# The first FFN product of the rows' first half against the second weight block, by seven products instead of eight

## The chip, the cores and the metric

One Trainium2 chip, eight cores. Each core runs the same program on one of eight batch entries; the cores do not talk to each other. The metric is the device time in microseconds (us) of the slowest core, median over runs. Lower is better.

## The reference, cut to what matters

Two layers of a transformer-like block run over x of shape 2048 x 1024 per core. The change lies in the feed-forward part of the second layer:

```
Wq1 = quantize(W1)      # values -1, 0, 1; W1 is 4096 x 1024
Wq2 = quantize(W2)      # values -1, 0, 1; W2 is 1024 x 4096
h   = relu(xn @ Wq1.T + b1)
out = h @ Wq2.T + b2
x   = x + attention(xn) + out
```

`quantize(W)` is `clip(round(W / (mean(|W|) + 1e-5)), -1, 1)`. `xn` is the layer norm of the 2048 rows.

## The kernel before, in words

**Stages.** The work ends with eight feed-forward stages, e1 to e8 after the variables in the code. The 2048 rows of a core are cut into two halves p (0 and 1) of 1024 rows, and the 4096 hidden features into two blocks b (0 and 1) of 2048. `ffn1(p, b)` makes h for one half and one block (1024 x 1024 times 1024 x 2048), and `ffn2(p, b)` multiplies it by the matching half of W2 and adds into the residual rows. The order is e1 = ffn1(0, 0), e2 = ffn2(0, 0), e3 = ffn1_plain(0, 1), e4 = ffn2(0, 1), e5 = ffn1(1, 1), e6 = ffn2(1, 1), e7 = ffn1(1, 0), e8 = ffn2(1, 0). The text calls them stages 1 to 8.

**Seven products.** A matrix product of 2 x 2 blocks can be had with seven block products instead of eight (Strassen's scheme in Winograd's form), if sums of blocks are made first and the seven results are added up in a fixed pattern. Stages 1, 5 and 7 do this for `ffn1`, and all `ffn2` stages do it as well. Stage 3 alone is plain. One product here is four matmuls of 128 x 512 with a contraction of 128 each (`product`, L1037). A plain stage has 256 matmuls and a seven-product stage 224.

**ffn1 by seven products.** It runs over n = 0 to 7, 128 hidden features in each half of the block. Each n has three PSUM banks X, Y, Z and seven products. The steps are:

- `p1(n)`: A11 into X, then `keep` (an ACT copy of X to a temporary, L1073), token k1.
- `p2(n)`: A12 into Z, then `plus` on DVE (Z added to the temporary, L1077) and then directly `relu` on ACT (L1047).
- `p5(n)`: S1 into Y, then `keep`, token ky. `p6(n)`: S2 into X, which must wait for k1, then `keep`, token k2.
- `p3(n)`: S4 into Y, which must wait for ky, then `plus`. Its relu is the separate step `r12(n)`.
- `p7(n)`: S3 into X, which must wait for k2, then `plus` (token 22) and directly `relu`.
- `p4(n)`: A22 into X, which must wait for token 22, then `relu` straight from PSUM.

Here A11, A12, A21, A22 are blocks of the quantized W1 and S1, S2, S3, S4 are sums of them. S3 is written over A21. The right-hand operands are four blocks of xn and four sums of them, which `x_sum` (L883) makes; the sums for p = 0 exist since before stage 1.

**Queues.** Every engine has one queue (`Queue`), and its instructions run in the order in which the Python code issues them. An instruction whose token has not come holds up all that is behind it on its engine. That order is written by hand. It is also set by `between(k)` or `side(k)`, a function that each stage calls after each step, and that puts other work into the queues:

- `Units.step` prepares quantized weights. `begin` is an ACT activation over 128 x 1024 (L793) that waits for the unit's load, `end` is a DVE operation (L801), and after it the next load is issued on SP. `lag=1` means that a unit's `end` is issued one step after its `begin`. `w1v` holds the 16 units of W1's second block (in stage 2), `w2v` those of W2's second block (in stage 3). Four stage buffers serve them.
- `Sums.make(n)` makes up to n block sums on DVE (L858). A sum over piece k can be issued only when four more units have ended. `w1s[1]` has 16 sums (S1, S2, S4, S3, four pieces each), `w2s[1]` has 16 (T1, T2, T4, T3).

**ffn2** has 28 products of eight matmuls (1.73 us of TensorE each). Each is added on DVE into the residual (L1204), and a product that goes into the same bank waits for that add. For each u (0 to 3) DVE makes four sums of h (`h_sum`, L1163). The first two products (X1, Z2) of a stage need none of them, the third (Y5) needs the first, and also T1.

Of the kernel before, what the change touches and what calls it, by code (L numbers as in the profile page):

```python
# [18 lines left out]
TS = 512  # L19
# [71 lines left out]
def build_nc():  # L91
# [56 lines left out]
    R8 = [r.ap().bitcast(FP8) for r in R]  # L148
# [18 lines left out]
    pb = []  # L167
# [53 lines left out]
    freed, take = ps_ring()  # L221
# [19 lines left out]
    def xn(dc, t0, n):  # L241
        a = dc * CH + PAD + t0
        return XN[:, a:a + n]
# [599 lines left out]
    class Sums:  # L843
# [18 lines left out]
        def at(self, name, k):  # L862
# [2 lines left out]
            return q_done[self.u0 + 4 * k + 3]  # L865

    w1s = [Sums(w1_rule, w1_piece, 0, ("S1 S2 S4 S3".split(),)),
           Sums(w1_rule, w1_piece, 32, ("S1 S2 S4".split(), ["S3"]))]
    w2s = [Sums(w2_rule, w2_piece, 16, ("T1 T2 T4 T3".split(),)),
           Sums(w2_rule, w2_piece, 48, ("T1 T2 T4 T3".split(),))]  # L870

# [157 lines left out]
    def product(b, pairs, start, stop, *after):  # L1029

        n = len(pairs)
        tok = None
        for k, (lhs, rhs, *toks) in enumerate(pairs):
            if k == 0:
                toks = toks + list(after) + ([freed[b]] if start else [])
            fn = (lambda t, lhs=lhs, rhs=rhs, f=(start and k == 0), l=(k == n - 1):
                  t.matmul(pb[b][:, :], lhs, rhs, start=f, stop=l, skip_group_check=not (start and stop)))  # L1037
            if k == n - 1:
                tok = pe.do(fn, *toks)
            else:  # L1040
                pe.quiet(fn, *toks)
        return tok
# [3 lines left out]
    def relu(b, f, th, src, *after):  # L1046
        t = act.do(lambda s: s.activation(Hv[:, f, 512 * th:512 * th + 512], src, AF.Relu, scale=QUN ** -2,  # L1047
                                          bias=b1h[:, 16 * b + f:16 * b + f + 1]), t_b1h, *after)
        h_tok[f, th] = t
        return t  # L1050

    def ffn1_plain(p, b, w1t, between):
        for f in range(16):
            for th in range(2):
                bk = take()
                prs = []
                for dc in range(8):
                    lhs = R8[5][:, 8192 * (f // 8) + 1024 * dc + 128 * (f % 8):
                                8192 * (f // 8) + 1024 * dc + 128 * (f % 8) + 128]
                    prs.append((lhs, xn(dc, TS * (2 * p + th), TS), w1t("A11", dc % 4)))  # L1060
                tok = product(bk, prs, True, True)
                freed[bk] = relu(b, f, th, pb[bk][:, :], tok)
            between(f)
        return tok

    def ffn1(p, b, w1t, between):

        def mm(bk, name, n, rhs, start, stop, *after):
            return product(bk, [(w1_piece(name, k)[:, 128 * n:128 * n + 128], rhs[:, k, :], w1t(name, k))
                                for k in range(4)], start, stop, *after)  # L1070

        def keep(n, i, bk, tok):
            return act.do(lambda s: s.copy(tmp[n % 2][i], pb[bk][:, :]), tok, tmp_free[n % 2][i])  # L1073

        def plus(n, i, bk, tok, kept):
            o = tmp[n % 2][i]
            return dve.do(lambda v: v.tensor_tensor(o, pb[bk][:, :], o, ALU.add), tok, kept)  # L1077

        def xs(n):
            return Xs[:, n - 1]  # L1080

        bank, tk = {}, {}

        def p1(n):
            bank[n] = X, Y, Z = take(), take(), take()
            tk["k1", n] = keep(n, 0, X, mm(X, "A11", n, x_blk(p, 0, 0), True, False))

        def p7(n):
            X, i = bank[n][0], n % 2
            t = mm(X, "S3", n, xs(3), False, False, tk["k2", n], xs_tok[p, 3])  # L1090
            tk["22", n] = plus(n, 2, X, t, tk["ky", n])
            tmp_free[i][2] = relu(b, n + 8, 1, tmp[i][2], tk["22", n])

        def p5(n):
            tk["ky", n] = keep(n, 2, bank[n][1], mm(bank[n][1], "S1", n, xs(1), True, False, xs_tok[p, 1]))

        def p2(n):
            Z, i = bank[n][2], n % 2
            freed[Z] = t = plus(n, 0, Z, mm(Z, "A12", n, x_blk(p, 1, 0), True, True), tk["k1", n])
            tmp_free[i][0] = relu(b, n, 0, tmp[i][0], t)  # L1100

        def p4(n):
            X = bank[n][0]
            t = mm(X, "A22", n, xs(4), False, True, tk["22", n], xs_tok[p, 4])
            freed[X] = relu(b, n + 8, 0, pb[X][:, :], t)
            return t

        def p6(n):
            X = bank[n][0]
            tk["k2", n] = keep(n, 1, X, mm(X, "S2", n, xs(2), False, False, tk["k1", n], xs_tok[p, 2]))  # L1110

        def p3(n):
            Y = bank[n][1]
            freed[Y] = tk["12", n] = plus(n, 1, Y, mm(Y, "S4", n, x_blk(p, 1, 1), False, True, tk["ky", n]),
                                          tk["k2", n])

        def r12(n):
            tmp_free[n % 2][1] = relu(b, n, 1, tmp[n % 2][1], tk["12", n])

        for n in range(7):  # L1120
            p1(n)
            if n:
                r12(n - 1)
                p7(n - 1)
            between(2 * n)
            p5(n)
            p2(n)
            if n:
                p4(n - 1)
            between(2 * n + 1)  # L1130
            p6(n)
            p3(n)
        p1(7)
        r12(6)
        p7(6)
        between(14)
        p5(7)
        p6(7)
        p4(6)
        between(15)  # L1140
        p2(7)
        p7(7)
        between(16)
        p3(7)
        r12(7)
        between(17)
        return p4(7)
# [75 lines left out]
    def side(n):  # L1223
        if n >= 3:
            w2s[0].make(1)
# [9 lines left out]
    def side(n):  # L1235
        if n < 24 and n % 3 < 2:
            w1v.step(1, e1, ss_tok[0], lag=1)
            if n % 3 == 0:
                stash_store(2 + n // 3 // 4, n // 3 % 4, w2s[0].tok["T3", 3])
        if n == 24:  # L1240
            w1v.end(0, e1, ss_tok[0])
    e2 = ffn2(0, 0, w2s[0].at, False, side)
    w2v.load(4)


    def side(f):
        w1s[1].make(2 if f < 4 else 1, e1, ss_tok[1])
        if f < 11:
            w2v.step(2 - f % 2, e2, ss_tok[2], lag=1)
        if f == 11:  # L1250
            w2v.end(0, e2, ss_tok[2])
        if f < 4:
            x_sum(1, f + 1, e1)
        w2s[1].make(2, e2, ss_tok[2], ss_tok[3])
    w1s[1].todo, s3 = w1s[1].todo[:12], w1s[1].todo[12:]
    e3 = ffn1_plain(0, 1, w1s[1].at, side)
    w2s[1].make(16, e2, ss_tok[2], ss_tok[3])
    w1s[1].todo += s3

    def side(n):  # L1260
        if n >= 4:
            w1s[1].make(1, e3)
        if n in (7, 13, 20):
            c = 8 + 2 * (7, 13, 20).index(n)
            res_load(c)
            res_load(c + 1)
# [110 lines left out]
```

How the kernel before makes its waits and increments, by code:

```python
    def emit(self, eng):  # L56
        seen = {}
        for after, fn, sem, inc in self.prog:
            for tok in after:
                if tok is None:
                    continue
                s, v = tok
                if seen.get(s.name, 0) < v:
                    seen[s.name] = v
                    eng.wait_ge(s, v)
            inst = fn(eng)
            if inst is not None and inc:
                inst.then_inc(sem, inc)
```

## Time and profile before

| | |
|---|---|
| median of 3 runs | 982.5 us (980.26 to 982.51) |
| span of the profiled execution, slowest core | 976.9 us (cores 971.7 to 976.9) |
| granted TensorE clock, all cores | 1.000 |
| TensorE matmul busy | 951.2 us, 97% of the span |
| DVE, ACT busy | 525.5 us (54%), 423.8 us (43%) |

The span runs from the first to the last instruction of one profiled execution. What lies around it is not recorded for that execution by itself; the median of the runs stands 5.6 us above the span. Busy times of TensorE are modelled, and consecutive matmuls overlap in the record: one takes 379 ns by its row, but they start 216 ns apart. The same holds for short operations on the other engines, which overlap by about 0.1 us.

### The profile page before, as it was taken

How to read it: one execution, taken by the hardware profiler on the slowest of the kernel's cores; microseconds unless marked ns; L12 is line 12 of the kernel's file. 1: busy time of each engine (PE TensorE's matmuls, PEld its weight loads, DVE VectorE, ACT ScalarE, POOL GpSimd, SP SyncE). 2: the span in 40 equal slices, each digit the busy share in tenths (PEclk: the TensorE clock that was granted, in tenths of full speed). 3: DMA queues.
4: the chain of work that ended last, by engine and by line, in shares of the span. 5: the costliest groups of instructions: out<-in, count | busy, mean ns of one | idle time of the engine just before them, and what ended most of it. 6: DMA issues, size and time to landing. Idle time of an engine off the chain costs nothing.

```text
span 976.9 us, 13376 instructions; the slowest of 8 cores (971.7 to 976.9 us)
## 1 busy us (share of the span) xinstructions
PE 951.2 (97%) x4560; PEld 435.9 (45%) x4560; DVE 525.5 (54%) x793; ACT 423.8 (43%) x681; POOL 113.2 (12%) x99
## 2 busy tenths in 40 slices
PE   4799999999999999999999999999999999999998
PEld 1345444434454445444444444444444444444443
DVE  0479105664234514463569867786987433643364
ACT  0556433423666674435326326634670066006600
POOL 3110000015300610170132000000000000000000
PEclk9999999999999999999999999999999999999999
DMA  9899914128989888335783429296423410404022
GB/s 134 185 227 232 161 41 134 48 57 257 218 238 301 220 265 255 97 94 168 187 253 97 163 101 333 80 252 212 162 92 120 177 49 2 150 3 149 1 87 87
DMA packets 63157, 148.63 MB, mean 152 GB/s; under 512 B 21970, under 2 KB 22354, under 8 KB 63090
## 3 DMA queue, kind: packets, MB, share of 16 engines
q1 hardware_dynamic: 51538, 118.25, 40.4%
q0 software_dynamic: 11264, 29.43, 13.5%
q8 instruction: 38, 0.62, 0.3%
q14 instruction: 29, 0.24, 0.1%
q10 hardware_dynamic: 288, 0.10, 0.0%
HBM read 132.09 MB, written 24.12 MB: 160 GB/s over the span
## 4 chain that ended last, share of the span: by engine, by line
PE 85%; DMA 7%; DVE 4%; issue 2%; ACT 1%; POOL 1%; SPq 0%; DVEq 0%; ACTq 0%; POOLq 0%
PE pb L1037 37%; PE pb L234 35%; PE pb L685 11%; DMA R<-WoT 2%; DMA R<-kern 2%; DMA XR<-x 1%; DMA R<-W1T 1%; POOL R L82 1%; PE pb L312 1%; ACT R L345 1%; DVE R L537 1%; DVE xnat L301 0%; PE pb L544 0%; DVE R L538 0%; DVE P L1077 0%
## 5 line engine op out<-in xcount | busy, mean ns | idle before, releaser
L1037 PE MATMUL pb<-XN,R 128*128 128x512 bf16 x544 | 125.9, 379 | 0.0
L234 PE MATMUL pb<-R,XN 128*128 128x512 bf16 (+3 forms) x576 | 118.9, 361 | 0.7 <-ACT R L350 0.5
L1204 DVE TENSOR_TENSOR R<-pb,R 128x512 f32<-128x512 f32 x112 | 77.2, 691 | 62.2 <-PE pb L1037 61.8
L1073 ACT COPY P<-pb 128x512 f32<-128x512 f32 x72 | 41.2, 577 | 140.8 <-PE pb L1037 140.8
L1037 PE MATMUL pb<-XR,R 128*128 128x512 bf16 x384 | 91.2, 379 | 0.8 <-ACT P L1073 0.3
L1077 DVE TENSOR_TENSOR P<-pb,P 128x512 f32<-128x512 f32 x72 | 49.8, 692 | 75.9 <-PE pb L1037 43.1
L1037 PE MATMUL pb<-R,V 128*128 128x512 fp8e4 x384 | 88.2, 379 | 0.0
L1037 PEld LDWEIGHTS pb<-XN,R 128*128 128x128 fp8e4 x544 | 53.2, 98 | 64.2
L858 DVE TENSOR_TENSOR R<-R 128x1024 fp8e4<-128x1024 fp8e4 x64 | 79.1, 1251 | 1.6
L234 PEld LDWEIGHTS pb<-R,XN 128*128 128x128 bf16 x576 | 53.9, 98 | 58.3 <-issue 4.4
L793 ACT ACTIVATE R<-R,col 128x1024 f32<-128x1024 f32 x48 | 58.8, 1243 | 38.7 <-DMA R<-W1T 30.0
L591 ACT ACTIVATE R<-R 128x1024 f32<-128x1024 f32 x64 | 67.2, 1051 | 17.5 <-DMA R<-W1T 12.3
L234 PE MATMUL pb<-R 128*128 128x512 bf16 x320 | 69.6, 379 | 0.8 <-ACT R L345 0.8
L1047 ACT ACTIVATE V<-P,smallS 128x512 bf16<-128x512 f32 x72 | 52.0, 722 | 28.4 <-DVE P L1077 27.7
L685 PE MATMUL pb<-V,P 128*128 128x512 bf16 x272 | 63.9, 379 | 0.0
L685 PE MATMUL pb<-R,XN 128*128 128x512 bf16 x256 | 60.5, 379 | 0.0
L234 PE MATMUL pb<-XN 128*128 128x512 bf16 (+3 forms) x320 | 59.5, 347 | 0.0
L234 PE MATMUL pb<-V,P 128*128 128x512 bf16 x272 | 59.4, 379 | 0.0
L1037 PE MATMUL pb<-R,P 128*128 128x512 fp8e4 x256 | 58.2, 379 | 0.8 <-DVE R L1204 0.8
L1037 PE MATMUL pb<-R,xnat 128*128 128x512 fp8e4 x256 | 57.9, 379 | 0.6 <-DVE R L1204 0.4
L1037 PEld LDWEIGHTS pb<-XR,R 128*128 128x128 fp8e4 x384 | 37.3, 98 | 47.0 <-issue 3.0
L1037 PEld LDWEIGHTS pb<-R,V 128*128 128x128 bf16 x384 | 37.5, 98 | 45.4 <-issue 0.4
(112 smaller groups left out, 1096.0 us busy)
## 6 DMA issues: line engine op xcount, KB each, us to landing
R<-W1T SPq DMA_DIRECT2D x56, 512.0 KB, 6.9
R<-W2T SPq DMA_DIRECT2D x56, 512.0 KB, 5.6
XR<-x SPq DMA_DIRECT2D x16, 512.0 KB, 8.6
R<-x POOLq DMA_DIRECT2D x16, 512.0 KB, 11.2
res_d<-R POOLq DMA_DIRECT2D x16, 512.0 KB, 7.9
R<-res_d SPq DMA_DIRECT2D x16, 512.0 KB, 4.8
out<-R SPq DMA_DIRECT2D x32, 256.0 KB, 2.1
R<-kern SPq DMA_DIRECT2D x4, 1024.0 KB, 11.7
```

Source lines behind the costliest of these rows:

```text
L82: q.prog.append((after, lambda e: e.dma_start(dst, src, **kw), self.sem, 16))
L234: t.matmul(o, lhs, rhs, start=f, stop=l))
L312: fn = (lambda p, dc=dc: p.transpose(pbB[b][:, dc * 128:(dc + 1) * 128], o[:, dc * 128:(dc + 1) * 128], ident[:, :]))
L591: st_used[k] = act.do(lambda s, k=k, u=u: s.activation(st_slot[k], st_slot[k], AF.Abs, accum_out=wsum[:, u:u + 1]), st_land[u], t_ldb[2])
L685: t.matmul(pb[bs[hf]][:, :], lhs, rhs, start=f, stop=l))
L793: t = act.do(lambda s: s.activation(src, src, AF.Relu, bias=c_q, scale=rq[:, u // 16 % 2:u // 16 % 2 + 1]), q_tok[u], t_thr[0])
L858: v.tensor_tensor(o, x, y, ALU.add if op == "+" else ALU.subtract, saturate=False),
L1037: t.matmul(pb[b][:, :], lhs, rhs, start=f, stop=l, skip_group_check=not (start and stop)))
L1047: t = act.do(lambda s: s.activation(Hv[:, f, 512 * th:512 * th + 512], src, AF.Relu, scale=QUN ** -2, bias=b1h[:, 16 * b + f:16 * b + f + ...
L1073: return act.do(lambda s: s.copy(tmp[n % 2][i], pb[bk][:, :]), tok, tmp_free[n % 2][i])
L1077: return dve.do(lambda v: v.tensor_tensor(o, pb[bk][:, :], o, ALU.add), tok, kept)
L1204: t = dve.do(lambda v, y=y, bk=bk: v.tensor_tensor(y, pb[bk][:, :], y, ALU.add), tok, y_done.get((c, hf), r_tok[c]))
```

## The change

Stage 3 becomes `ffn1(0, 1)` with a new flag `late=True`, and `ffn1_plain` goes. With `late`, the first two n are issued in an order of their own. W1's block sums for the second block move: eight (S1, S2) are issued in stage 2, in its `side`, and the other eight (S4, S3) behind the last add of stage 2, before stage 3. Before, S1, S2 and S4 were issued in stage 3 and S3 in stage 4. The sums of xn for the second half (`x_sum(1, ...)`) move from stage 3 to stage 4. The units of W2's second block stay in stage 3, one per `between` from the third call on (two at the calls 6 and 12), with one block sum of W2 per call.

```diff
     w1s = [Sums(w1_rule, w1_piece, 0, ("S1 S2 S4 S3".split(),)),
-           Sums(w1_rule, w1_piece, 32, ("S1 S2 S4".split(), ["S3"]))]
+           Sums(w1_rule, w1_piece, 32, ("S1 S2".split(), ["S4"], ["S3"]))]
...
-    def ffn1(p, b, w1t, between):
+    def ffn1(p, b, w1t, between, late=False):
...
-        for n in range(7):
+        if late:
+            p1(0)
+            p2(0)
+            p1(1)
+            between(0)
+            p2(1)
+            p5(0)
+            p6(0)
+            between(1)
+            p5(1)
+            p3(0)
+            r12(0)
+            p6(1)
+            between(2)
+            p7(0)
+            p3(1)
+            r12(1)
+            p7(1)
+            between(3)
+            p4(0)
+        for n in range(2 if late else 0, 7):
             p1(n)
-            if n:
+            if late and n == 2:
+                p4(1)
+            elif n:
                 r12(n - 1)
                 p7(n - 1)
             between(2 * n)
             p5(n)
             p2(n)
-            if n:
+            if n and not (late and n == 2):
                 p4(n - 1)
...
+        if n % 3 == 2 or n >= 24:
+            w1s[1].make(1, e1, ss_tok[1])
+    front, w1s[1].todo = w1s[1].todo[8:], w1s[1].todo[:8]
     e2 = ffn2(0, 0, w2s[0].at, False, side)
+    w1s[1].make(16, e1, ss_tok[1])
+    w1s[1].todo = front
+    w1s[1].make(8, e1, ss_tok[1])
     w2v.load(4)
...
-    def side(f):
-        w1s[1].make(2 if f < 4 else 1, e1, ss_tok[1])
-        if f < 11:
-            w2v.step(2 - f % 2, e2, ss_tok[2], lag=1)
-        if f == 11:
+    def side(n):
+        if n >= 2:
+            w2v.step(2 if n in (6, 12) else 1, e2, ss_tok[2], lag=1)
+            w2s[1].make(1, e2, ss_tok[2], ss_tok[3])
+        if n == 17:
             w2v.end(0, e2, ss_tok[2])
-        if f < 4:
-            x_sum(1, f + 1, e1)
-        w2s[1].make(2, e2, ss_tok[2], ss_tok[3])
-    w1s[1].todo, s3 = w1s[1].todo[:12], w1s[1].todo[12:]
-    e3 = ffn1_plain(0, 1, w1s[1].at, side)
+    e3 = ffn1(0, 1, w1s[1].at, side, late=True)
     w2s[1].make(16, e2, ss_tok[2], ss_tok[3])
-    w1s[1].todo += s3
 
     def side(n):
-        if n >= 4:
-            w1s[1].make(1, e3)
+        if n in (4, 7, 10, 13):
+            x_sum(1, (4, 7, 10, 13).index(n) + 1, e3)
```

## Rows read from the trace of the kernel before

**Rows 1.** The page: busy us, share of the span and instructions of each engine.

```profile
PE 951.2 (97%) x4560; PEld 435.9 (45%) x4560; DVE 525.5 (54%) x793; ACT 423.8 (43%) x681; POOL 113.2 (12%) x99
```

**Rows 2.** Stages 1 to 4: length, busy PE, PEld, DVE, ACT, POOL; clock, DMA share, GB/s.

```profile
576.10:625.25 49.15, 48.70 (x225) 21.78 (x224) 34.63 (x41) 32.53 (x54) 0.53 (x1) 1.00 0.62 214
625.25:675.58 50.33, 48.99 (x226) 21.65 (x224) 37.76 (x61) 20.64 (x18) 0.00 (x0) 1.00 0.81 239
675.58:730.83 55.25, 55.25 (x257) 25.05 (x256) 48.42 (x50) 37.82 (x47) 0.00 (x0) 1.00 0.34 117
730.83:779.33 48.50, 48.50 (x226) 21.77 (x224) 31.75 (x47) 0.69 (x1) 0.00 (x0) 1.00 0.40 141
```

**Rows 3.** Groups by line and form from 500 us on: busy us, mean ns, idle before.

```profile
L858 DVE TENSOR_TENSOR R<-R 128x1024 fp8e4<-128x1024 fp8e4 x64 | 79.1, 1251 | 1.6
L1204 DVE TENSOR_TENSOR R<-pb,R 128x512 f32<-128x512 f32 x112 | 77.2, 691 | 62.2 <-PE pb L1037 61.8
...
L1047 ACT ACTIVATE V<-P,smallS 128x512 bf16<-128x512 f32 x72 | 52.0, 722 | 28.4 <-DVE P L1077 27.7
L1077 DVE TENSOR_TENSOR P<-pb,P 128x512 f32<-128x512 f32 x72 | 49.8, 692 | 75.9 <-PE pb L1037 43.1 <-ACT P L1073 32.8
L1073 ACT COPY P<-pb 128x512 f32<-128x512 f32 x72 | 41.2, 577 | 140.8 <-PE pb L1037 140.8
L793 ACT ACTIVATE R<-R,col 128x1024 f32<-128x1024 f32 x32 | 39.2, 1245 | 16.7 <-DMA R<-W2T 8.4 <-DMA R<-W1T 8.1
...
L1047 ACT ACTIVATE V<-pb,smallS 128x512 bf16<-128x512 f32 x56 | 36.7, 677 | 15.4 <-PE pb L1037 15.1
...
L801 DVE TENSOR_SCALAR R<-R 128x1024 fp8e4<-128x1024 f32 x32 | 21.7, 687 | 1.1 <-ACT R L793 1.0
```

**Rows 4.** TensorE in order of time: start us, us, operation, count, [idle before].

```profile
581.78 1.89 PE L1037 MATMUL pb<-XR,R 128*128 128x512 bf16 x8 [0.30 <-ACT P L1073]
...
593.86 1.89 PE L1037 MATMUL pb<-XR,R 128*128 128x512 bf16 x8
...
630.91 1.89 PE L1037 MATMUL pb<-R,P 128*128 128x512 fp8e4 x8 [0.32 <-DVE R L1204]
...
675.58 55.42 PE L1037 MATMUL pb<-XN,R 128*128 128x512 bf16 x256
```

**Rows 5.** DVE in order of time, stages 1 and 2 (columns as in 4).

```profile
577.01 2.54 DVE L858 TENSOR_TENSOR R<-R 128x1024 fp8e4<-128x1024 fp8e4 x2
...
579.55 0.68 DVE L1077 TENSOR_TENSOR P<-pb,P 128x512 f32<-128x512 f32 x1
...
595.00 0.69 DVE L1077 TENSOR_TENSOR P<-pb,P 128x512 f32<-128x512 f32 x1 [0.89 <-PE pb L1037]
...
664.30 0.69 DVE L801 TENSOR_SCALAR R<-MC 128x1024 fp8e4<-128x1024 f32 x1 [2.14 <-ACT MC L793]
...
675.85 0.69 DVE L1204 TENSOR_TENSOR R<-pb,R 128x512 f32<-128x512 f32 x1 [0.96 <-PE pb L1037]
```

**Rows 6.** ACT in order of time, stage 1 and the start of stage 3 (columns as in 4).

```profile
580.33 0.72 ACT L1047 ACTIVATE V<-P,smallS 128x512 bf16<-128x512 f32 x1 [1.64 <-DVE P L1077]
580.96 1.19 ACT L1073 COPY P<-pb 128x512 f32<-128x512 f32 x2
...
592.73 0.57 ACT L1073 COPY P<-pb 128x512 f32<-128x512 f32 x1
...
595.78 0.72 ACT L1047 ACTIVATE V<-P,smallS 128x512 bf16<-128x512 f32 x1 [0.40 <-DVE P L1077]
...
679.88 1.23 ACT L793 ACTIVATE MC<-MC,col 128x1024 f32<-128x1024 f32 x1
681.01 1.23 ACT L793 ACTIVATE b2r<-b2r,col 128x1024 f32<-128x1024 f32 x1
```

**Rows 7.** TensorE in order of time at the kernel's start, with forms.

```profile
9.21 6.32 PE L358 MATMUL pb<-R 128*128 128x512 bf16 x16 [9.21 <-DMA R<-WoT]
...
32.54 1.89 PE L358 MATMUL pb<-R 128*128 128x512 bf16 x8 [1.99 <-DMA R<-WoT]
```

More of the change, by code:

```diff
@@ L1050, in relu @@
         return t
[L1052 to L1064, printed above, removed]
-    def ffn1(p, b, w1t, between):
+    def ffn1(p, b, w1t, between, late=False):
         def mm(bk, name, n, rhs, start, stop, *after):
```

## The prediction

> **What bounds the kernel now.** I read the page first: TensorE is busy 97% of the span [rows 1], so at first sight each matmul taken away is time gained. Then I cut the trace into stages [rows 2]. The reader should see that stage 3 is the only one without any wait (55.25 us for 256 matmuls, 0.216 us each [rows 4]), while DVE is busy 48.4 us of it and ACT 37.8. Stage 1, which already has seven products, is done in 49.15 us, but ACT is busy only 32.5 us there. Its ACT carries no weight units. So I next read prices by form [rows 3] and the order of the queues in stage 1 [rows 4 to 6], because the new stage 3 is stage 1 plus what DVE and ACT now do in stage 3.
>
> **Prices used.** One product of four matmuls takes 0.863 us (4 x 0.216). On ACT and DVE operations that follow one another start about 0.09 us closer than they last: 580.33 to 580.96 is 0.63 for a 0.72 row, 679.88 to 681.01 is 1.13 for 1.23 [rows 6]. With that, from [rows 3]: `keep` 0.49, `relu` from SBUF 0.63, from PSUM 0.57, `begin` 1.13 to 1.15 (I take 1.13), `plus`, residual add, `h_sum` and `end` 0.60 each, a block sum 1.16. Latencies, start to start: `keep` to the product behind it 0.82 (580.96 to 581.78), product to `plus` 1.14 (593.86 to 595.00), `plus` to `relu` 0.78 (595.00 to 595.78), `plus` to the product behind it 0.84, which is one `plus` and 0.15 [rows 4 to 6].
>
> **Removed.** 32 matmuls less, 32 x 0.216 = 6.9 us, all on the path, because stage 3 has no wait now.
>
> **Stage 2, eight sums added.** DVE is busy 37.8 of 50.3 us [rows 2]; 8 x 1.16 = 9.3 makes 47. S1 and S2 can be made only as units end, so they fall at the steps 8, 11, 14, 17, 20, 23, 24, 25, each before an add for which a bank waits. An add may be some 0.9 us late (a product of 1.73 less the 0.84). In most places that covers the sum. Near 664 us it doesn't: DVE has just lost 2.14 us waiting for ACT [rows 5], and the next adds come 1.1 us later. Bounds: nothing, if the 3 us that DVE idles at the end absorb it, and 3 us. I take 1.2.
>
> **Start of stage 3.** S4 and S3 stand behind the last add (675.85, so DVE goes on at 676.45 [rows 5]). Eight sums at 1.16 end at 685.75. Behind them in DVE's queue stands the `plus` of p2(0), and on ACT its `relu` stands ahead of k1(1), ky(0) and everything else. So ACT does k1(0) and then waits: `relu` 686.5, k1(1) 687.15, second `relu` 687.65, ky(0) 688.3. TensorE has six more products to do after p1(0) and comes to p3(0) at 675.58 + 7 x 0.863 = 681.6; p3(0) must wait for ky(0), so it starts at 688.3 + 0.82 = 689.1. Stall: **7.5 us**. Stage 1 shows the same in small: two sums there (577.01, 2.54 us) push the first `plus` to 579.55, `relu` and copies follow to 580.96, and TensorE loses 0.30 us waiting for ACT [rows 4 to 6]. With the late order's longer head start, eight sums instead of two are still far too many. S4 and S3 themselves are on time at that point (S4 by 681.1).
>
> **Clock.** TensorE stands idle 9.21 us at the kernel's start, and its first 16 matmuls take 6.32 us where 16 at full pace take 15 x 0.216 + 0.38 = 3.62: 2.7 us more. After idle times up to 1.99 us there is no such loss, 8 take 1.89 [rows 7]. Both ends are bounds, 0 and 2.7. An idle of 7.5 is nearer to 9.21, so I add 2.5 (ACT, queued up, absorbs a little). The granted clock reads 1.00 in all stages [rows 2].
>
> **Middle of stage 3.** Per n, ACT has three copies, three `relu` from SBUF, one from PSUM and now two `begin`: 1.47 + 1.89 + 0.57 + 2.26 = 6.2 us, against 7 x 0.863 = 6.04 on TensorE. Worse, there is a closed chain: k2(n), 0.82, p7(n), 1.14, `plus`, 0.78, `relu`; then ACT in its order `relu` 0.63, `begin` 1.13, ky 0.49, `relu` 0.63, `relu` 0.57, `begin` 1.13, k2(n+1): 2.74 + 4.58 = 7.32 us. Without `begin` it is 5.06, which is why stage 1 never feels it (k2 at 592.73, that `relu` at 595.78 [rows 6]). Queue from p3(0): r12(0) at 689.1 + 1.14 + 0.78 = 691.0, then 10.3 us of ACT work (three copies, five `relu` from SBUF and two from PSUM, four `begin`) to k2(2) at 701.3. Four turns to k2(6), two of them with a third `begin`: 4 x 7.32 + 2.26 = 31.5, so 732.8. From there to the end of the last product: 7.1 us to the last p7's `plus`, 0.84, 0.86: 8.8, so 741.6. The stage now ends at 730.83: **+10.8 us**, which holds the 6.9 gained and the 7.5 lost; if only TensorE counted after p3(0), the 49 products left would end at 731.4. Other load on DVE (2 `end`, 2 sums, 3 `plus` per n: 5.3 us) fits under 7.3. Loads too: a buffer is used again four units later, some 12 us here.
>
> **Stage 4.** Four pieces of T1 to T3 can't be issued before the last unit ends, in call 17, so they stand on DVE ahead of the first `h_sum`. After the last p7's `plus` (7.1 after k2(6)) DVE has a sum, `plus`, a sum, an `end`, four sums: 0.6 + 1.16 + 0.6 + 1.16 + 0.6 + 4.64 = 8.8, so `h_sum` at 15.9 and Y5 at 16.75. TensorE is there at 8.8 + 3.45 = 12.25. Stall 4.5, and 0.7 more where X6 waits for X1's add, which stands behind four `h_sum` (stage 2 has lost 0.32 so [rows 4]): **5.2 us**. This idle lies nearer to 1.99 than to 9.21, so no clock loss. The `x_sum` moved here (four of 1.2 us) replace four sums of 1.16 in a stage with 16 us of free DVE [rows 2]: nothing; if they fell on late adds, up to 1 us. Stages 5 to 8 get the same data: nothing.
>
> **Sum.** 1.2 + 10.8 + 2.5 + 5.2 = 19.7 us. Against the profiled span: 976.9 to 996.6. The median of the runs lies 5.6 above that span, so **1002 us**.
>
> **A rule that speaks against the change.** The Trainium skill, TensorE: Matmul & The Clock Gate, section "Why this matters for your kernels", tells authors to leave no longer idle gaps between bursts of matmuls, or the clock falls back to half. For the first gap that is what [rows 7] make likely. By its wording the second gap (4.5 us) is one as well, which is the first rival below.
>
> **Rivals.**
> *Both gaps cost clock.* For it: 4.5 us is more than any idle time before which full pace is seen. Against: nearer to 1.99 than to 9.21. It adds 2.7: 1005.
> *ACT doesn't pace the stage.* The stalls of both ends stay, but TensorE runs through the middle, because ACT's waits and `begin` overlap better than the chain says. For it: total ACT work, 50 us, is near TensorE's 48.4. Against: the chain has no slack in it that I can find. Then 0.9 (stage 3, with a short wait at the end) + 2.5 + 4.2 + 1.2 = 8.8, so 991.
> *The late order covers the burst: faster.* TensorE has 6 us of products before p3(0). If the first `plus` reached DVE before S4 and S3, or these took under 1.8 us together (0.23 each), p3(0) would start on time; that is the point of decision. Then 1.2 - 6.9 = -5.7 and the ends covered too: 977. Against it: the queue order in the code, and 1251 ns for a sum [rows 3].
> *The removed matmuls are only exchanged for waits (no change).* A head stall of 6 us and nothing else: 982.
>
> **How the numbers follow.** Chances: my sum 0.50 (997 to 1006), both gaps 0.12, ACT not pacing, alone or in part, 0.26 (985 to 997), faster 0.08, no change 0.04. The range for 8 in 10 takes in ACT's rival and the clock's, less its outermost part: 987 to 1008. My likeliest case alone: 997 to 1006. No change means within 0.3% (2.9 us), about what a measurement of this kernel can tell. Slower 0.88, same 0.04, faster 0.08.
>
> **What would show it.** In the profile after: a hole of 7 us on TensorE some 6 us into stage 3, released by ACT (a copy, L1073); on DVE eight L858 in a row before it; matmuls of over 379 ns behind it. Short holes of 1 to 2 us per n later, released by copies, and a stage 3 of about 68 us. A hole of 4 to 5 us on TensorE 3.5 us into stage 4, released by DVE's `h_sum` (L1163), behind four L858. Stage 2 between 50 and 53 us. I am wrong if DVE doesn't run the eight sums in one block, or if TensorE has no holes between n = 3 and 6.

## The result, and the profile after

The changed kernel takes 1005.1 us (median of 4 runs, 1002.9 to 1006.9) against 982.5. The ratio to the kernel before is 1.0245, with a 95% interval of 1.0223 to 1.0267, so 24 us slower. The ratio is taken over the fast executions alone; the two medians lie 22.6 us apart. The profiled execution took 1006.9 us, 2 us more than its span of 1004.9.

The page's first row, as [rows 1]: TensorE is busy 95% instead of 97%, with 32 matmuls fewer and yet 3.7 us more busy time.

```profile
PE 954.9 (95%) x4528; PEld 433.5 (43%) x4528; DVE 538.8 (54%) x817; ACT 436.6 (43%) x705; POOL 113.3 (11%) x99
```

The stages by themselves, as in [rows 2]: first stages 2, 3 and 4, then four stretches inside them. The column after the engines is the granted TensorE clock.

```profile
626.81:679.51 52.70, 49.36 (x225) 21.39 (x224) 46.47 (x69) 20.71 (x18) 0.00 (x0) 1.00 0.82 229
679.51:752.61 73.10, 56.47 (x226) 22.72 (x225) 47.08 (x58) 50.40 (x70) 0.00 (x0) 0.88 0.27 87
752.61:807.57 54.96, 50.41 (x226) 22.21 (x224) 39.68 (x55) 1.30 (x2) 0.00 (x0) 0.97 0.37 125
```

```profile
693.60:700.10 6.50, 6.43 (x17) 2.45 (x18) 1.38 (x2) 3.60 (x6) 0.00 (x0) 0.54 0.01 3
...
718.80:723.50 4.70, 4.65 (x14) 1.83 (x15) 3.47 (x5) 3.44 (x5) 0.00 (x0) 0.64 0.39 137
...
743.70:748.90 5.20, 5.19 (x17) 2.05 (x18) 3.79 (x6) 3.74 (x6) 0.00 (x0) 0.67 0.00 0
...
760.90:766.20 5.30, 5.26 (x17) 2.12 (x18) 4.47 (x7) 0.00 (x0) 0.00 (x0) 0.68 0.13 49
```

This is core 3, the slowest. Its stage 2 has later loads than most cores (the last `begin` comes 46.9 us into the stage, on core 1 42.4), so the table below gives the median of the eight cores. A stage is counted from its first matmul to the next stage's first. The numbered names are the experiments, explained further down.

| kernel | stage 2 | stage 3 | stage 4 | ratio to before |
|---|---|---|---|---|
| before | 49.1 | 55.2 | 48.5 | |
| predicted | 50.3 | 68.6 | 53.7 | 1.020 |
| changed | 49.9 | 71.8 | 55.0 | 1.0245 |
| 1 no begin (work left out) | 49.4 | 61.0 | 55.3 | 1.0132 |
| 2 begin behind p6 | 49.5 | 65.7 | 54.7 | 1.0180 |
| 3 S3 behind plus | 49.4 | 66.7 | 55.0 | 1.0188 |
| 4 begin on GpSimd | 49.6 | 74.3 | 55.1 | 1.0282 |
| 5 no tail sums (left out) | 49.4 | 71.9 | 49.7 | 1.0190 |
| 6 no stage-2 sums (left out) | 49.1 | 71.4 | 55.0 | 1.0243 |
| 7 three moves | 49.4 | 61.9 | 52.1 | 1.0142 |
| 10 all left out | 49.1 | 50.9 | 49.7 | 0.9968 |
| 11 moves with plain | 49.4 | 55.2 | 48.4 | 1.0004 |

Stages 2 to 4 grow by 0.8 + 16.6 + 6.5 = 23.9 us, which is the whole loss. Where it lies inside them, TensorE shows in order of time (start us, us, operation, count, and in brackets the idle time before it with what ended it). Shown are the starts of stage 3 and 4 and the holes.

```profile
679.51 3.62 PE L1037 MATMUL pb<-XN,R 128*128 128x512 bf16 x16
682.97 2.75 PE L1037 MATMUL pb<-XR,R 128*128 128x512 bf16 x12
693.67 1.87 PE L1037 MATMUL pb<-XN,R 128*128 128x512 bf16 x4 [7.95 <-ACT P L1059]
695.33 3.62 PE L1037 MATMUL pb<-XR,R 128*128 128x512 bf16 x8
698.74 1.46 PE L1037 MATMUL pb<-XN,R 128*128 128x512 bf16 x4
...
707.19 1.89 PE L1037 MATMUL pb<-XN,R 128*128 128x512 bf16 x8 [0.78 <-ACT P L1059]
...
718.85 2.40 PE L1037 MATMUL pb<-XR,R 128*128 128x512 bf16 x8 [2.04 <-ACT P L1059]
...
734.27 1.89 PE L1037 MATMUL pb<-XR,R 128*128 128x512 bf16 x8 [1.02 <-ACT P L1059]
...
743.71 5.30 PE L1037 MATMUL pb<-XR,R 128*128 128x512 bf16 x16 [2.04 <-ACT P L1059]
...
755.21 2.32 PE L1037 MATMUL pb<-R,V 128*128 128x512 fp8e4 x10 [1.15 <-DVE R L801]
760.94 5.30 PE L1037 MATMUL pb<-R,P 128*128 128x512 fp8e4 x16 [3.41 <-DVE P L1171]
```

Seven products run, then TensorE stands for 7.95 us until an ACT copy (L1059, `keep`) releases p3(0). After that, holes return in every turn, released by `keep` (one of 0.15 us at the end by DVE). In stage 4 there are two, released by DVE. Behind four holes matmuls are slow. From 743.71 and 760.94 on, 16 take 5.30 us, where 16 at full pace take 3.6. Behind 693.67 it is worse: from 695.33 to 698.74 eight start 0.43 us apart instead of 0.216.

DVE over the same time shows the burst of eight sums with the first two `plus` (L1063) behind it, and the four sums between stage 3 and the first `h_sum` (L1171). The row at 689.47 answers to 579.55 in [rows 5], where two sums stood ahead:

```profile
680.39 9.16 DVE L858 TENSOR_TENSOR R<-R 128x1024 fp8e4<-128x1024 fp8e4 x8
689.47 0.68 DVE L1063 TENSOR_TENSOR P<-pb,P 128x512 f32<-128x512 f32 x1
691.54 0.69 DVE L1063 TENSOR_TENSOR P<-pb,P 128x512 f32<-128x512 f32 x1 [1.39 <-ACT P L1059]
...
755.17 5.02 DVE L858 TENSOR_TENSOR R<-R 128x1024 fp8e4<-128x1024 fp8e4 x4
760.11 0.68 DVE L1171 TENSOR_TENSOR P<-V 128x1024 bf16<-128x1024 bf16 x1
```

ACT at the start, and then one turn of the chain (copies of k2 and k1 at 726.26, the same pair again at 733.55):

```profile
690.25 0.72 ACT L1047 ACTIVATE V<-P,smallS 128x512 bf16<-128x512 f32 x1 [8.98 <-DVE P L1063]
690.88 0.57 ACT L1059 COPY P<-pb 128x512 f32<-128x512 f32 x1
...
692.96 1.54 ACT L1059 COPY P<-pb 128x512 f32<-128x512 f32 x3
...
726.26 1.22 ACT L1059 COPY P<-pb 128x512 f32<-128x512 f32 x2
727.72 0.72 ACT L1047 ACTIVATE V<-P,smallS 128x512 bf16<-128x512 f32 x1 [0.24 <-DVE P L1063]
728.89 0.72 ACT L1047 ACTIVATE V<-P,smallS 128x512 bf16<-128x512 f32 x1 [0.45 <-DVE P L1063]
729.52 1.23 ACT L793 ACTIVATE b2r<-b2r,col 128x1024 f32<-128x1024 f32 x1
730.65 0.56 ACT L1059 COPY P<-pb 128x512 f32<-128x512 f32 x1
731.22 0.72 ACT L1047 ACTIVATE V<-P,smallS 128x512 bf16<-128x512 f32 x1
731.85 0.67 ACT L1047 ACTIVATE V<-pb,smallS 128x512 bf16<-128x512 f32 x1
732.42 1.23 ACT L793 ACTIVATE R<-R,col 128x1024 f32<-128x1024 f32 x1
733.55 1.06 ACT L1059 COPY P<-pb 128x512 f32<-128x512 f32 x2
```

The turn is 7.29 us (726.26 to 733.55), with two `begin` (L793) in it, and ACT waits only 0.24 (ahead of 727.72) and 0.45 us in it.

### The profile page after: what moved, and what is told of

The parts are those of the page before. It is cut to its first block, busy times and chain, and to the rows that moved or that the text cites. A ratio compares the mean times of both kernels' runs of the same rounds, so it can differ in the third digit from the quotient of the medians.

```text
span 1004.9 us, 13440 instructions; the slowest of 8 cores (997.2 to 1004.9 us)
## 1 busy us (share of the span) xinstructions
PE 954.9 (95%) x4528; PEld 433.5 (43%) x4528; DVE 538.8 (54%) x817; ACT 436.6 (43%) x705; POOL 113.3 (11%) x99
## 4 chain that ended last, share of the span: by engine, by line
PE 80%; DMA 7%; DVE 5%; ACT 3%; issue 3%; POOL 1%; SPq 0%; DVEq 0%; ACTq 0%; POOLq 0%
PE pb L234 37%; PE pb L1037 31%; PE pb L685 11%; DMA XR<-x 2%; DMA R<-WoT 2%; DMA R<-W1T 2%; DVE R L858 2%; DMA P<-Wd 1%; ACT R L793 1%; DVE P L1063 1%; POOL R L82 1%; ACT P L1059 1%; DVE xnat L301 1%; DVE R L1212 0%; ACT V L1047 0%
## 5 line engine op out<-in xcount | busy, mean ns | idle before, releaser
L1037 PE MATMUL pb<-XR,R 128*128 128x512 bf16 x512 | 125.7, 389 | 6.6 <-ACT P L1059 6.0
L1059 ACT COPY P<-pb 128x512 f32<-128x512 f32 x96 | 54.4, 577 | 151.1 <-PE pb L1037 151.0
L1063 DVE TENSOR_TENSOR P<-pb,P 128x512 f32<-128x512 f32 x96 | 66.3, 691 | 97.1 <-PE pb L1037 54.3
L1037 PE MATMUL pb<-XN,R 128*128 128x512 bf16 x384 | 96.0, 385 | 10.8 <-ACT P L1059 10.8
L1047 ACT ACTIVATE V<-P,smallS 128x512 bf16<-128x512 f32 x96 | 69.3, 722 | 50.7 <-DVE P L1063 50.1
L1037 PEld LDWEIGHTS pb<-XR,R 128*128 128x128 fp8e4 x512 | 50.5, 100 | 72.4 <-issue 17.2
L858 DVE TENSOR_TENSOR R<-R 128x1024 fp8e4<-128x1024 fp8e4 x64 | 79.0, 1248 | 0.9
L793 ACT ACTIVATE R<-R,col 128x1024 f32<-128x1024 f32 x48 | 58.8, 1242 | 43.3 <-DMA R<-W1T 34.9
L591 ACT ACTIVATE R<-R 128x1024 f32<-128x1024 f32 x64 | 67.3, 1052 | 19.7 <-DMA R<-W1T 11.5
L1037 PEld LDWEIGHTS pb<-XN,R 128*128 128x128 fp8e4 x384 | 37.7, 99 | 58.9 <-issue 16.0
```

Of the source, the lines that this page charges most:

```text
L591: st_used[k] = act.do(lambda s, k=k, u=u: s.activation(st_slot[k], st_slot[k], AF.Abs, accum_out=wsum[:, u:u + 1]), st_land[u], t_ldb[2])
L793: t = act.do(lambda s: s.activation(src, src, AF.Relu, bias=c_q, scale=rq[:, u // 16 % 2:u // 16 % 2 + 1]), q_tok[u], t_thr[0])
L858: v.tensor_tensor(o, x, y, ALU.add if op == "+" else ALU.subtract, saturate=False),
```

## The experiments

Kernels run on one chip together share their runs of the kernel before; I compare ratios, and 0.001 of ratio is about 1 us.

**1. No begin.** In `Units.begin`, for the 16 units of W2's second block:

```diff
+            if u >= 48:
+                self.open.append((u, q_tok[u]))
+                return
             t = act.do(lambda s: s.activation(src, src, AF.Relu, ...
```

> The changed kernel, but ACT's step over the 16 units of W2's second block is left out in stage 3 (the values of that block are not what they should be from then on; DVE's step waits for the load itself). Theory (closed chain over ACT): without begin the turn is 5.06 us, below TensorE's 6.04, so all holes on TensorE behind p3(0) go, and the clock falls in the middle with them; the 8 us hole in front of p3(0) stays. Stage 3 falls from 73.1 us to about 59, the run from 1005 to about 991. Rival A (DVE paces the stage with its sums and steps): stage 3 stays above 70, the run above 1002. Rival B (the holes come only from the clock's fall after the first hole): the same, above 1000.

Measured: ratio 1.0132 [1.0112, 1.0153], 11 us less than the changed kernel (14 were expected), and stage 3 at 61.0 (expected 59). TensorE in this kernel, from the first hole on; in all of stage 3 three more holes are left, of 0.57, 0.57 and 0.43 us:

```profile
689.88 1.86 PE L1040 MATMUL pb<-XN,R 128*128 128x512 bf16 x4 [7.95 <-ACT P L1062]
...
710.72 1.89 PE L1040 MATMUL pb<-XR,R 128*128 128x512 bf16 x8 [0.57 <-ACT P L1062]
```

So ACT's `begin` makes nearly all of the holes in the middle; number 10 shows what the three left stand behind. DVE, whose work is the same (46.4 us here, 47.1 in the changed kernel), doesn't pace the stage: rival A is out. The big hole and its clock loss are still there, and the later ones went all the same: rival B is out.

**2. One begin behind p6.** In stage 3's loop:

```diff
+            if late:
+                p6(n)
+                between(2 * n + 1)
+                p3(n)
+                continue
             between(2 * n + 1)
             p6(n)
```

> The changed kernel, with every second between of stage 3 moved from ahead of p6(n) to behind it, so that one begin per n is issued behind k2(n), where ACT waits for p7's plus anyway. Same work. Theory (closed chain): the turn falls from 7.32 to 6.2 us, ACT's pure work: four turns give 4.5 us, and shorter holes leave out some of the clock falls of 2 to 2.5 us each, so 5 to 10 us less: about 997. Rival (ACT's volume alone paces the stage, wherever begin stands): no change, 1005.

Measured: ratio 1.0180 [1.0153, 1.0206], 6.4 us less. The same instructions stand in ACT's queue, one `begin` per n one place later, behind k2. ACT in order of time: the `begin` behind k2(n) of three turns in a row.

```profile
712.07 1.25 ACT L793 ACTIVATE R<-R,col 128x1024 f32<-128x1024 f32 x1
...
718.23 1.25 ACT L793 ACTIVATE MC<-MC,col 128x1024 f32<-128x1024 f32 x1
...
724.41 1.25 ACT L793 ACTIVATE R<-R,col 128x1024 f32<-128x1024 f32 x1
```

The turn is now 6.16 and 6.18 us. With `begin` as before, ACT's volume did not set the time; the place of `begin` in the chain did. Now the turn is as long as ACT's own work for one n, 6.19 us by the prices of the prediction.

**3. S3 behind the first two plus.**

```diff
-    w1s[1].make(8, e1, ss_tok[1])
+    w1s[1].make(4, e1, ss_tok[1])
...
     def side(n):
+        if n == 1:
+            w1s[1].make(4, e1, ss_tok[1])
```

> The changed kernel, with the four S3 sums moved behind the first two plus of stage 3 on DVE (S4's four stay ahead of them). Same work. Theory (the first plus stands behind the burst, and ACT's queue behind that plus): plus of p2(0) starts 4.6 us earlier, the hole ahead of p3(0) shrinks from 7.95 to about 3.3 us, and no clock fall follows it: 4.6 + 2.5 = 7 us less, about 998. Rival A (p3(0) waits for S4 itself): the hole stays at 8 us, 1005. Rival B (the time is only moved on, p7(0) then waits for S3 as long): a new hole of over 3 us ahead of p7(0), 1002 to 1005.

Measured: ratio 1.0188 [1.0166, 1.0210], 5.6 us less. TensorE at p3(0) and behind it, on core 2, the slowest:

```profile
685.25 1.02 PE L1037 MATMUL pb<-XN,R 128*128 128x512 bf16 x4 [3.41 <-ACT P L1059]
...
688.50 0.38 PE L1037 MATMUL pb<-XR,R 128*128 128x512 bf16 x1 [0.72 <-DVE R L858]
...
690.39 1.89 PE L1037 MATMUL pb<-XR,R 128*128 128x512 bf16 x7 [0.65 <-ACT P L1059]
```

The hole at p3(0) shrinks from 7.95 to 3.41 us, as worked out. On core 2 two more follow, of 0.72 (for S3 itself, DVE L858) and 0.65 us, and take 1.4 of the 4.5 back. Core 2 is the exception. On the seven others these two holes don't show, because the matmuls behind the 3.41 us hole are slow and lose 1.7 to 3.1 us. The expectation that no clock fall follows was wrong there, which is why 5.6 us came out and not 7. Rival A is out; rival B holds for that small part.

**4. Begin on GpSimd.** In `Units`, for u >= 48:

```diff
+            if u >= 48:
+                t = pool.do(lambda g: g.tensor_scalar(src, src, rq[:, 1:2], -QUN, ALU.mult, ALU.max),
+                            q_tok[u], t_thr[0])
+                self.open.append((u, t))
+                return
...
+                if u >= 48:
+                    unit_done(u, dve.do(lambda v, dst=dst, src=src: v.tensor_scalar(
+                        dst, src, QUN, -QUN, ALU.min, ALU.max, saturate=False), t, *after))
+                    continue
```

> The changed kernel, with the first step over W2's second block (16 units, stage 3) on GpSimd instead of ACT, as one multiply and a lower bound, and DVE's step as an upper bound. Full work. Theory (closed chain over ACT): as without begin, stage 3 about 59 us and the run about 991, provided that GpSimd takes no more than 3 us for a unit and DVE keeps its durations (sum 1.25, plus 0.69). Rival (DVE and GpSimd disturb one another, or GpSimd is slower than that): DVE's durations rise while GpSimd works, or the last units end late and stage 4 begins with a longer hole; 995 or more.

Measured: ratio 1.0282 [1.0262, 1.0303], slower still. The rival is right in both of its conditions, but stage 4 (55.1 us) does not begin with a longer hole. GpSimd and DVE in order of time:

```profile
719.93 3.69 POOL L794 TENSOR_SCALAR MC<-MC,col 128x1024 f32<-128x1024 f32 x1
```

```profile
720.06 1.53 DVE L807 TENSOR_SCALAR R<-R 128x1024 fp8e4<-128x1024 f32 x1 [0.41 <-POOL R L794]
...
752.44 0.68 DVE L807 TENSOR_SCALAR R<-R 128x1024 fp8e4<-128x1024 f32 x1
```

A unit takes GpSimd 3.69 us and more (two units during the burst take 10.41), ACT 1.23. And DVE's `end` (L807 here) takes mostly 1.4 to 1.5 us while GpSimd works and 0.68 once it is done (752.44). The holes on TensorE become fewer but longer, up to 4.83 us. The first grows to 9.63, because DVE's burst of eight sums takes 10.84 us instead of 9.16 with GpSimd at work.

**5. No tail sums.** 

```diff
     e3 = ffn1(0, 1, w1s[1].at, side, late=True)
-    w2s[1].make(16, e2, ss_tok[2], ss_tok[3])
+    for name, k in w2s[1].todo:
+        assert k == 3
+        w2s[1].tok[name, k] = q_done[63]
+    w2s[1].todo = []
```

> The changed kernel without the last four block sums of W2's second block (the piece k = 3 of T1, T2, T4, T3), which stand on DVE between stage 3 and the first sums of h; the products use what lies there. Theory (DVE's queue at the start of stage 4): the hole of 3.41 us ahead of Y5 goes, and with it the slow matmuls behind it (1.7 us), about 5 us less than the changed kernel: ratio to the kernel before about 1.019 instead of 1.0245. The 1.15 us hole ahead of it, released by DVE's last step over a unit, stays. Rival (Y5 waits for the last relu of stage 3, not for the sums): the hole stays.

Measured: ratio 1.0190 [1.0163, 1.0217], 5.4 us less. Stage 4 is 49.7 us instead of 55.0. The only hole left at its start is the one of 1.15 us.

**6. No stage-2 sums.** 

```diff
-        if n % 3 == 2 or n >= 24:
-            w1s[1].make(1, e1, ss_tok[1])
...
-    w1s[1].make(16, e1, ss_tok[1])
+    for name, k in w1s[1].todo:
+        w1s[1].tok[name, k] = q_done[35 + 4 * k]
```

> The changed kernel without the eight block sums S1 and S2 of W1's second block in stage 2 (the products of stages 3 and 5 use what lies there). Theory (the sums make the adds of stage 2 late): stage 2 goes back from 52.7 to 50.3 us, as before the change, 2.4 us less: ratio about 1.022. Rival (stage 2 is longer because its loads come later, by chance of the run): no change of stage 2. Stages 3 and 4 stay as in the changed kernel.

Measured: ratio 1.0243 [1.0208, 1.0277]. Stage 2's median falls from 49.9 to the 49.1 of before, but it reads 49.4 or 49.5 in six other kernels that have all these sums, so they cost 0.3 us. The 52.7 us that I had read on core 3 were mostly that core's late loads: the rival is right for most of it.

**7. Three moves together.** Edits 2 and 3, and at the end of stage 3:

```diff
-            w2s[1].make(1, e2, ss_tok[2], ss_tok[3])
-        if n == 17:
-            w2v.end(0, e2, ss_tok[2])
+            if n == 16:
+                w2v.end(0, e2, ss_tok[2])
+            w2s[1].make(2 if n >= 13 else 1, e2, ss_tok[2], ss_tok[3])
```

> The changed kernel with three moves at once and no work left out: every second begin of stage 3 behind p6(n); S3's four sums behind the first two plus; the last unit's step one call earlier, with two sums of W2 per call from 13 on, so that fewer sums stand between stage 3 and 4. Theory (three separate waits): the gains add up, 6.4 and 5.6 us as measured for the first two and about 3 for the third, 15 us less: ratio about 1.009, still slower than before by the burst of four sums, ACT's 6.2 us per n against 6.04, and stage 2. Rival (the waits hide one another; what one move frees the next takes): less than 10 us, ratio above 1.014.

Measured: ratio 1.0142 [1.0110, 1.0173], 10 us less (15 were expected). By the medians of the stages the gains nearly add up. In stage 3 it is 6.1 and 5.1 us alone and 9.9 together, and the third move brings 2.9 in stage 4; stages 2 to 4 shrink by 13.3 us in the profiled execution, the fastest of its four. That is the outer end of what the interval of the ratio allows (7 to 13 us), so how much is lost by taking them together stays open. Part of the third gain is taken back at once. TensorE at the end of stage 3 and the start of stage 4:

```profile
736.17 1.02 PE L1037 MATMUL pb<-XR,R 128*128 128x512 bf16 x4 [1.20 <-DVE P L1063]
...
741.42 0.38 PE L1037 MATMUL pb<-R,V 128*128 128x512 fp8e4 x1 [0.99 <-ACT V L1047]
742.90 5.30 PE L1037 MATMUL pb<-R,P 128*128 128x512 fp8e4 x16 [1.10 <-DVE P L1176]
```

The two sums now ahead of the last `plus` delay it, so the last p4 waits 1.20 us and the last `relu` comes late for Z2 (0.99, ACT L1047). The three holes of about 1 us, the last two with a single matmul between them, also cost clock on four cores of eight (5.30 us for 16). The ratio of 1.0142 is at the edge of what the rival said, and its interval reaches to both sides.

**8. Holes in the dense stage of the kernel before.** In `ffn1_plain`, with a further token for each matmul of the product:

```diff
+                if th == 0:
+                    for m in range({2: 2, 4: 5, 7: 8, 10: 12, 12: 3, 13: 3, 14: 3}.get(f, 0)):
+                        hole = act.do(lambda s: s.copy(tmp[0][1], tmp[0][0]), tok, hole)
```

> The kernel before, with holes put into its dense stage 3: ahead of f = 2, 4, 7 and 10 TensorE waits for a chain of 2, 5, 8 and 12 copies on ACT that begins when the product before has ended, and ahead of f = 12, 13 and 14 for three copies each. No work of the kernel is left out. The holes should be about 1.5, 3, 4.5 and 6.5 us, and three of 2 us with 3.5 us of matmuls between them. What I want to see is the granted clock behind each. Theory 1 (the clock falls by the length of one hole alone): none behind 1.5 and 2 us, full fall behind 6.5; the three short holes in a row are like one. Theory 2 (short holes close together count as well): the clock also falls at or behind the second or third of the three.

Holes came out longer than meant, as the copies stood behind other ACT work: 3.27, 5.38, 8.63, 10.31 and three of 2.85 us (the kernel took 1024 us). Lost behind them, as the length of the following group less what it takes at full pace: 3.27 us, nothing on three cores and 1.3 to 1.7 us on five; 5.38 and up, 1.3 to 2.9 us on all eight; the first 2.85, 1.3 to 3.0 on all eight, the second 1.7 on three, the third nothing. No hole was short enough to tell the two theories apart.

**9. Shorter holes.** 

```diff
+                m = {2: 256, 5: 512, 8: 768, 11: 512, 12: 512, 13: 512}.get(f, 0)
+                if th == 0 and m:
+                    hole = pool.do(lambda g, m=m: g.tensor_add(PF[:, 0:m], PF[:, 0:m], PF[:, 1024:1024 + m]), tok)
```

> The kernel before, with holes put into its dense stage 3, now by one add on GpSimd that waits for the product before and that the next product waits for: 256 columns ahead of f = 2, 512 ahead of f = 5, 768 ahead of f = 8, and 512 each ahead of f = 11, 12 and 13, with 3.45 us of matmuls between these. Holes of about 1.3, 1.9, 2.6 and three of 1.9 us. No work of the kernel is left out. The run before with holes by ACT lost clock behind single holes of 3.3 us and up and behind each of two holes of 2.85 us close together. Theory 1 (length of one hole): a single 1.9 us hole costs no clock and neither do the three. Theory 2 (holes close together count together): the single 1.3 and 1.9 cost nothing, behind the second or third of the close ones 16 matmuls take 5.3 instead of 3.6 us, on some cores at least.

Measured once, over the eight cores: nothing lost behind 1.19 and 1.94 us on any core; behind 2.97, 1.3 to 1.7 us on five. The three close ones came out between 1.66 and 2.64 us; on four cores one of them cost 1.4 to 1.7 us, on four none. TensorE of core 2:

```profile
694.71 10.52 PE L1037 MATMUL pb<-XN,R 128*128 128x512 bf16 x48 [1.93 <-ACT R L793]
708.20 11.83 PE L1037 MATMUL pb<-XN,R 128*128 128x512 bf16 x48 [2.97 <-POOL P L1059]
721.95 3.61 PE L1037 MATMUL pb<-XN,R 128*128 128x512 bf16 x16 [1.93 <-POOL P L1059]
727.82 5.30 PE L1037 MATMUL pb<-XN,R 128*128 128x512 bf16 x16 [2.26 <-POOL P L1059]
```

48 matmuls take 10.52 us at full pace and 11.83 behind 2.97 us; 16 take 3.61 behind the 1.93 us hole and 5.30 behind the next, 2.26 us, which begins 3.6 us later. Theory 2 called this, but it doesn't follow: all holes that cost something were longer than 1.94 us, and no single hole between 1.94 and 2.97 us was tried here. Other traces speak both ways. In the changed kernel's stage 2 single holes of 2.23 and 2.83 us (core 6) and 2.88 us (core 4) cost nothing, while 2.04 us with 1.04 us shortly ahead cost 1.7 in stage 3. But the kernel before has five holes of 0.82 to 1.99 us close together at its start, and TensorE keeps its full clock there (slowest core, columns as in [rows 2]):

```profile
15.90:34.40 18.50, 11.29 (x48) 4.25 (x48) 0.18 (x1) 1.33 (x2) 0.00 (x0) 1.00 1.06 184
```

So holes of under 2 us with eight matmuls between them cost nothing, while those of 0.99 and 1.10 us in number 7, with one matmul between them, did on four cores. What decides for holes of 2 to 3 us, which cost on some cores and not on others, stays open.

**10. All left out.** Edits 1 and 5 together, and

```diff
-    w1s[1].make(16, e1, ss_tok[1])
-    w1s[1].todo = front
-    w1s[1].make(8, e1, ss_tok[1])
+    for name, k in w1s[1].todo + front:
+        w1s[1].tok[name, k] = q_done[35 + 4 * k]
```

> The changed kernel with all four things left out that the theory holds against it: ACT's begin over the 16 units of W2's second block, the 16 block sums of W1's second block (stage 2 and the burst), and the last four block sums of W2. The seven products stay. Theory (these four are all that stands between the 32 matmuls and their gain): no hole over 1.2 us on TensorE in stages 2 to 4, stage 3 about 49 us, ratio to the kernel before 0.993 to 0.996. Rival (a cause not named is left): ratio above 1.000.

Measured: ratio 0.9968 [0.9955, 0.9981], 3 us faster than before, just outside the range that I gave. Stage 3 is 50.9 us (expected 49), 4.4 less than before instead of 6.9. Three holes are left in it (0.57, 0.56 and 0.43 us), each of which also loses the 0.16 us by which matmuls overlap: 2.0 of the 2.5 us. They stand behind work of W2's block that was not left out, DVE's `end` and sums. The first of them, on DVE, ACT and TensorE:

```profile
693.68 1.22 DVE L861 TENSOR_TENSOR R<-R 128x1024 fp8e4<-128x1024 fp8e4 x1
694.81 0.69 DVE L1066 TENSOR_TENSOR P<-pb,P 128x512 f32<-128x512 f32 x1
695.60 0.72 ACT L1050 ACTIVATE V<-P,smallS 128x512 bf16<-128x512 f32 x1 [1.74 <-DVE P L1066]
697.51 1.89 PE L1040 MATMUL pb<-XR,R 128*128 128x512 bf16 x8 [0.57 <-ACT P L1062]
```

The `plus` starts behind the sum with no idle time of DVE between them, its `relu` waits 1.74 us for it, and the copy behind that `relu` comes late for TensorE. The third hole ends with a `plus` of DVE, also behind a sum. So the theory's four things were not all. Stage 4 pays 1.2 more. What the seven products bring here, with these four things taken away, is 3 us.

**11. The moves with the plain stage.** Stage 3 is `ffn1_plain` again, the rest is the changed kernel:

```diff
-    e3 = ffn1(0, 1, w1s[1].at, side, late=True)
+    def side(f):
+        if f < 11:
+            w2v.step(2 - f % 2, e2, ss_tok[2], lag=1)
+        if f == 11:
+            w2v.end(0, e2, ss_tok[2])
+        w2s[1].make(2, e2, ss_tok[2], ss_tok[3])
+    e3 = ffn1_plain(0, 1, w1s[1].at, side)
```
 Since S3 is made over A21, the plain stage multiplies by S3 where it should by A21.

> One part of the change alone: the block sums of W1 and the sums of xn at their new places, but stage 3 plain with 256 matmuls, with the units' steps at their old pace. No work left out. Theory (the plain stage waits for nothing that DVE makes, so the burst costs nothing there; only stage 2 pays for its eight sums): stage 3 stays at 55.25 us without holes, stage 2 is 2 to 3 us longer, ratio 1.002 to 1.003. Rival (the moves themselves cost, whatever the form of the stage): holes in stage 3 or 4, ratio above 1.006.

Measured: ratio 1.0004 [0.9993, 1.0015], less than the 1.002 to 1.003 expected. TensorE runs stage 3 in one piece, while DVE makes its burst of eight sums from 674.47 on:

```profile
673.59 55.42 PE L1037 MATMUL pb<-XN,R 128*128 128x512 bf16 x256
```

The moved sums cost nothing that can be measured. The loss comes from the seven products standing behind them, and from `begin` in the seven products' queue.

No version here beats the kernel before with all its work in it. The best order found (number 7) is 14 us slower than before, 17 us from number 10, which has its four pieces of work left out.

## Why the prediction was right, step by step

The forecast was 1002 us, the sum 19.7 us; measured are 1005 and 24. The number is nearer than the sum, since the medians lie only 22.6 us apart: that part is luck.

**Removed, 6.9 us.** Right as a count, but only 4.4 of it showed in stage 3 even in number 10. It is not the form of the product that holds back the rest: stage 5 of the kernel before, also seven products with 224 matmuls, takes 48.7 us, and its DVE is busy 17.3 us. In stage 3 DVE's `end` and sums of W2 stand ahead of the `plus` that the chain needs, which the plain stage doesn't need.

**Stage 2, 1.2 us.** Too high; 0.3 us by number 6 and the other medians. Probably late adds are caught up in the idle times that follow; no run shows this by itself.

**Start of stage 3, 7.5 us.** Right; the row says 7.95, and 8.1 counted as in the forecast, from the time at which p3(0) could have started. The order of events is the one forecast: burst, `plus`, `relu`, copies, p3(0). The 0.6 us were mostly a wait I had missed: the second `plus` needs k1(1), which itself stands behind the first `relu` (DVE 691.54, 1.39 us idle for ACT). Number 3 shows the cause: with half the burst the hole is 3.41 us.

**Middle of stage 3.** The closed chain is right: 7.29 us for the turn against 7.32, 6.16 with one `begin` behind k2 against 6.19, and three holes of 0.57 us at most without `begin`. The two turns with a third `begin` were mis-sized: 9.44 us (p7 from 709.41 to 718.85, and from 734.27 to 743.71) instead of 8.45. DVE's `end` waits there for the second `begin` (1.45 us idle for ACT at 713.29), and a `plus` stands behind it, for whose `relu` ACT waits 1.03 us. That is 2 us of the miss.

**Clock.** This is the other term that was too small, in its extent. I priced one fall, behind the first hole, at 2.5 us, and took gaps near 1.99 us as free by [rows 7]. The granted clock fell there (0.54 in the stretch at 693.6); the matmuls behind that hole lose 1.9 to 3.1 us, by core. It also fell behind a hole of 2.04 us in the middle, with one of 1.04 us shortly ahead, on seven cores of eight (0.64 at 718.8; the matmuls up to 724.85 take 1.7 us more than at full pace), behind the next such pair on core 3 alone (0.67 at 743.7), and behind the hole of 3.41 us in stage 4 on all (0.68). The last costs 1.7 us too. Core 6, the one without the fall in the middle, has the shortest stage 3, 69.8 us. The rival "both gaps cost clock" was thus right that the gap in stage 4 costs clock, at 1.7 us and not 2.7, beside my own case and not in place of it; that it names 1005 us is luck. The Trainium skill, TensorE: Matmul & The Clock Gate, section "Why this matters for your kernels", warns of the longer gaps, and the fall behind 3.41 us agrees. The falls behind 2.04 us are not covered by what it says; there the measurement decides.

**Stage 3 in all.** On core 3 the stage is 73.1 us against 68.6 forecast, and the account closes: 0.6 us at the start, 0.3 between p3(0) and the third k2 (15.0 us against 12.2 and the 2.5 for the clock), 2.0 in the two long turns, 0.8 in the turn with slow matmuls (8.12 us instead of 7.32), 0.8 at the end behind the last fall. The other cores don't have the last; the median is 71.8.

**Stage 4, 5.2 us.** 6.5 measured: 1.15 + 3.41 + 1.7 of slow matmuls, and 0.3 because matmuls don't overlap across the two holes. The place and the cause are right (number 5). I had 4.5 and 0.7. The 1.15 us hole I hadn't seen: X1 needs the last unit of W2, whose `end` is issued in the last call; since TensorE has waited there already, less is left to wait for at Y5. The 0.7 us ahead of X6 don't show. The forecast that this idle time costs no clock was wrong by the 1.7 us.

By the medians of the stages that is 4.2 of the 4.3 us missed: 3.3 in stage 3 and 1.3 in stage 4, less 0.4 in stage 2.

**The rivals.** "ACT doesn't pace the stage" is out by 1 and 2, "the late order covers the burst" by the hole of 7.95 us itself and by 3. The loads, which I had called free, show nowhere as a wait in stage 3.

## What to carry to other kernels

Before work is taken from the bounding engine, count not only what the others have to do but the closed chains through their queues: a helper operation in such a chain costs its full length per turn, and nothing when it stands where its engine waits anyway (7.29 against 6.16 us, same work). A burst on an in-order queue costs what stands behind it: eight sums cost nothing ahead of a stage that doesn't need DVE, and 8 us ahead of one whose second product does. And a stage that runs without a wait has a worth that its count of matmuls doesn't show: of 6.9 us taken away, 4.4 came back in number 10, where most of the helper work was left out and the rest still stood in the chain.

## What the runs showed of the hardware

- The TensorE clock can fall behind holes of 2 to 3 us, but not each time. In a dense stage, single holes of 1.19 and 1.94 us cost nothing on any core, 2.97 and 3.27 us cost 1.3 to 1.7 us on five cores of eight, 5.38 us and more cost 1.3 to 2.9 us on all. A hole of 2.04 us with one of 1.04 us shortly ahead cost 1.7 us on seven cores of eight, and the same pair 25 us later on one. Of three holes of 1.66 to 2.64 us close together one cost 1.4 to 1.7 us on four cores. Five holes of 0.82 to 1.99 us close together at the start of the kernel before left the granted clock at 1.00; holes of 0.99 and 1.10 us with a single matmul between them cost 1.7 us on four cores.
- A GpSimd operation over 128 x 1024 in fp32 (one operand, two steps) took 3.69 us and more against 1.23 on ACT. Meanwhile DVE's single-operand step over the same buffers went from 0.68 to as much as 1.53 us, and eight block sums from 9.16 to 10.84, while DVE's `plus` out of PSUM stayed at 0.69.
